# The gathers of a step wait until the last gather of the step before them has landed

**Profiler page.** How to read it: one execution, slowest core, us unless ns; L and a number is a source line. 1 busy time by engine, 2 the same in 40 slices (tenths; PEclk the granted TensorE clock), 3 DMA queues, 4 the chain that set the end, 5 groups by cost and what they waited for, 6 DMA issues and landing times.

```text
span 3704.7 us, 32387 instructions
## 1 busy us (share of the span) xinstructions
PE 3304.3 (89%) x7952; PEld 1476.1 (40%) x7952; DVE 2673.6 (72%) x6852; ACT 2380.5 (64%) x3795; POOL 1891.1 (51%) x1861
## 2 busy tenths in 40 slices
PE   6897999999999999999999999999999999994625
PEld 3333444444444444444444444444444444442212
DVE  2025887868787787869777787878777786878761
ACT  3335676767767676667767676667767776565443
POOL 0014564665555564655556465655556465555541
PEclk8998999999999999999999999999999999997858
DMA  2314243433444244434534244434434344232312
GB/s 108 134 51 169 59 156 101 158 97 114 144 135 133 72 152 110 154 90 130 145 118 150 61 163 109 133 107 135 145 91 148 88 158 113 88 96 57 80 34 46
DMA packets 131020, 419.70 MB, mean 113 GB/s; under 512 B 55696, under 2 KB 55952, under 8 KB 106128
## 3 DMA queue, kind: packets, MB, share of 16 engines
q0 software_dynamic: 91136, 202.10, 21.4%
q1 hardware_dynamic: 39696, 215.53, 16.1%
HBM read 281.18 MB, written 136.31 MB: 113 GB/s over the span
## 4 chain that ended last, share of the span: by engine, by line
PE 35%; DVE 19%; POOL 18%; issue 11%; ACT 10%; DMA 6%; ACTq 0%; DVEq 0%; POOLq 0%; SPq 0%
POOL v L396 16%; PE gen_ps L818 14%; PE gen_ps L809 13%; PE conv_ps L847 7%; DVE u L735 5%; DMA u<-marked_rows,chosen 4%; DVE idx L633 4%; DVE top L616 3%; DVE ce L558 3%; ACT away L447 2%; DVE h L743 2%; ACT hot L454 2%; POOL u L403 2%; ACT score L523 2%; ACT z L476 1%
## 5 line engine op out<-in xcount | busy, mean ns | idle before, releaser
L396 POOL DMA_INDIRECT v<-gram_rows,cell x1280 | 1300.3, 1016 | 1154.4 <-DVE cell L639 788.6
L847 PE MATMUL conv_ps<-xh,wc 128*128 128x512 f32 x3072 | 1346.5, 594 | 58.7 <-ACT xa L494 58.3
L809 PE MATMUL gen_ps<-ct,dt 128*128 128x512 f32 x2048 | 956.7, 619 | 62.1 <-ACT ct L437 32.9
L818 PE MATMUL gen_ps<-dn,z 128*128 128x512 f32 x2048 | 907.4, 599 | 37.1 <-ACT h L487 19.8
L847 PEld LDWEIGHTS conv_ps<-xh,wc 128*128 128x128 f32 x3072 | 575.9, 189 | 800.4 <-issue 799.8
L403 POOL DMA_INDIRECT u<-marked_rows,chosen x512 | 525.7, 1027 | 410.3 <-DVE chosen L643 259.3
L809 PEld LDWEIGHTS gen_ps<-ct,dt 128*128 128x128 f32 x2048 | 397.2, 199 | 540.0 <-issue 500.3
L818 PEld LDWEIGHTS gen_ps<-dn,z 128*128 128x128 f32 x2048 | 390.6, 192 | 520.0 <-issue 482.5
L616 DVE MAX8 top<-score 128x8 f32<-128x512 f32 x640 | 414.3, 688 | 252.0 <-ACT score L523 236.7
L735 DVE SCALAR_TENSOR_TENSOR u<-u,nl 128x512 f32<-128x512 f32 x768 | 530.1, 747 | 81.9 <-DMA u<-marked_rows,chosen 78.7
L523 ACT ACTIVATE score<-h 128x512 f32<-128x512 f32 x640 | 375.8, 602 | 255.3 <-DVE top L616 197.1
(11 more groups left out here) (96 smaller groups left out, 1542.4 us busy)
## 6 DMA issues: line engine op xcount, KB each, us to landing
xh<-x_skewed SPq DMA_DIRECT2D x128, 585.0 KB, 3.9
xa<-x_pairs SPq DMA_DIRECT2D x64, 1024.0 KB, 8.0
y_rows<-xa SPq DMA_DIRECT2D x64, 1024.0 KB, 11.0
y_rows<-rb POOLq DMA_DIRECT2D x64, 1024.0 KB, 8.6
v<-gram_rows,cell POOLq DMA_INDIRECT x1280, 2.3
u<-marked_rows,chosen POOLq DMA_INDIRECT x512, 5.4
dn<-atoms SPq DMA_DIRECT2D x1, 2048.0 KB, 8.0
gram_rows<-u SPq DMA_DIRECT2D x4, 256.0 KB, 2.0
```

What stands on the lines that cost most here:

```text
L396: pool.indirect_dma_start(v[:, g, k - 1, j, t:t + 1], None, cells, bass.IndirectOffsetOnAxis(ap=cell[:, g, k // (KMAX - 1), j, t:t + 1], a ...
L809: last = pe.matmul(to[:], dt_[:, a, d, :], ct[:, a, :], start=(a == 0), stop=(a == NA - 1))
L818: last = pe.matmul(to[:], z[:, t % 2, d // PATCH, d % PATCH, :], dn[:, d, :], start=(d == 0), stop=(d == ND - 1))
L847: last = pe.matmul(conv_ps[:, n], wc[:, m, :], xh[:, c % RING, n * CP + row:n * CP + row + CP, tap:tap + W], start=(m == 0), stop=(m == NT ...
```

**Timings so far.**

| what | before |
|---|---|
| time, median of 3 runs | 3705.24 us (3702.84 to 3707.73) |
| time of the profiled execution, its span | 3706.54 us, 3704.7 us |
| TensorE (PE) busy | 3304.3 us, 89% |
| VectorE (DVE) busy | 2673.6 us, 72% |
| ScalarE (ACT) busy | 2380.5 us, 64% |
| GpSimd (POOL) busy | 1891.1 us, 51% |
| mean granted TensorE clock | 0.948 |
| chain that ended last | PE 35%, DVE 19%, POOL 18%, issue 11%, ACT 10%, DMA 6% |
| gathers of cells (L396) | 1280, 1016 ns each; 2.3 us from issue to landing |
| gathers of rows (L403) | 512, 1027 ns each; 5.4 us from issue to landing |

**Reference program.**

```python
x = x + conv3x3(_gn(x), weight)
X = patches(_gn(x))                     # 1024 numbers a patch, 1024 patches an image
h = h_bar = D.T @ X                     # D: 512 atoms of length 1
for k in range(5):
    index = argmax(abs(h * ~mask))      # the next atom of each patch
    # one more row of the triangular factor L, from cells of G = D.T @ D
    # new coefficients x_stack from L
    h = h_bar - x_stack @ G[I]          # takes whole rows of G
x = x + unpatch(D @ coeffs)
```

**Change tried.** Before it issues a unit's gathers, GpSimd waits for the semaphore of the last gather of the unit in front: that of the row gather of tile 3 where the unit gathers rows, that of all last cell gathers where k is 4. No gather is added or dropped, and their order is kept.

```diff
+            def settle(img, g, k):
+
+                if k < KMAX - 1:
+                    pool.wait_ge(row_loaded[g][T - 1], at(img, 16 * (KMAX - 1), 16 * (k + 1)))
+                else:
+                    pool.wait_ge(v_last[g], at(img, 16 * T * k, 16 * T * k))
+
...
+            gathered = []
+
...
                 for n, (back, g, k) in enumerate(UNITS):
                     if here[back]:
+                        if gathered:
+                            settle(*gathered[-1])
+                        gathered.append((i - back, g, k))
                         gather(i - back, g, k)
                     for what in ADD_PLAN.get(n, ()):
                         if here[2]:
```

**Forecast.** It took a loop from TensorE through gathers, VectorE and ScalarE back to bound the period, with GpSimd's gather issue partly on the path. Of 6 us delay, 3 to 3.5 over 16 periods gave 50 us: 3755 us, range 3718 to 3805.

**After the run.** Run time went up by 1.7%.

| what | before | after |
|---|---|---|
| time, median | 3705.97 us (8 runs) | 3769.69 us (8 runs) |
| span of the profiled execution | 3704.7 us | 3762.9 us |
| mean granted TensorE clock | 0.948 | 0.947 |
| VectorE (DVE), GpSimd (POOL) busy | 2673.6, 1891.1 us | 2671.3, 1884.6 us |

The ratio of the times is 1.0171, with a 95% interval from 1.0160 to 1.0182: the change costs 63.7 us, 1.7%. Neither the clock nor any engine's work explains it. It is all in waits.

A forecast was written before the change was run, and what follows sets the result against it.

The forecast's parts named there:

- Unit 3 late by 4.5 to 5 us: GpSimd's start of unit 3, held until unit 2's last row lands at 1947.4 us: 4.5 us late, 5 if that landing moves.
- Unit 4 late by another 1.3 us, 6 in all: Unit 4 waits for a cell gather's landing, some 1.3 us more; the rows VectorE awaits come about 6 us later.
- Other places have slack: At the other added waits GpSimd waits for VectorE anyway, so no cost was counted there.
- 3 to 3.5 of the 6 us reach the end: Per period, part of the delay vanishes in VectorE's score waits and ScalarE's backlog; 3 to 3.5 us remain, 50 us over 16.
- The way to the other side: Delay goes wholly into score waits, rows land faster, saving 2.5 us in half the periods: 3685 us; chance of faster 0.05.

**Why the prediction was right, and where its terms were off.**

A unit is one step of the pursuit for one group of patches, the units of a period are counted here from 0, in the order of `UNITS`, and times within a period run from the first gather of unit 1. Unit 2 gathers 4 times cells and 4 times rows, unit 3 behind it 16 times cells, unit 4 then 8 times cells and 4 times rows. A period has ten of the added waits, one before each unit. The prediction gave 3755 us with a range of 3718 to 3805; measured were 3769.69 us, 63.7 us over the kernel before where 50 were forecast.

**Main cause.** The added waits for landings put off GpSimd's gathers for unit 4, which VectorE needs next: they start 5.4 us late with the change (4.9 us counted from the start of unit 1, and 0.48 us by which unit 1 itself starts later). VectorE's next search ends 4.1 us later, and each of 16 periods grows by 4.04 us, from 210.05 to 214.09: 64.6 us. The largest piece of that lateness is the one that was forecast, and it is shown: GpSimd may not issue the 16 cell gathers of unit 3 until the last row gather of unit 2 has landed, which takes 6.6 to 9.8 us while 2 MB of picture stores are under way and 3.5 to 3.8 us when SyncE holds them. This wait alone is enough for most of the loss: the kernel with it and none of the nine others took 3753.79 us, 46 us more than without any. But the nine others without it took 3751.42 us, 44 us more, so it isn't the only way to lose that much. Both ways end at the same place, 1.6 MB of picture loads by SyncE that unit 4's gathers meet when they are late. With these loads held until unit 4's rows had landed, and counted over the kernel before with the same hold (3690.47 us), the nine waits cost 9 us and all ten 45 us (3699.58 and 3735.22 us): there the wait before unit 3 is worth 36 us.

**Unit 3 late by 4.5 to 5 us.** The step was right for the period that was read (5.2 us), too large for the mean (3.8 us). The prediction took over the landing of one period of the kernel before, 11.5 us; with the change it took 8.2 us in the mean. It does come late because of the stores: when SyncE held them back, GpSimd did not wait for it any more. That it is late was not the whole loss: with the stores held in both kernels, the change still cost 52 us (3759.85 against 3707.95 us).

**Unit 4 late by another 1.3 us, 6 in all.** The 1.3 us stand for the landing of unit 3's last cell gather, for which unit 4 waits. (The prediction read unit 4's start one gather too early, at 1962.46 instead of 1963.71 us; the term of 1.3 us does not hang on it.) Measured 1.1 more and 4.9 in all from the start of unit 1. What was missed is the 0.48 us by which each added wait on GpSimd puts off the next gather even where it has nothing to wait for, so that unit 1 itself starts later. With it the lateness is 5.4 us. "Other places have slack" was wrong by that much.

**3 to 3.5 of the 6 us reach the end.** This term was too small: 4.04 of 5.4 did. VectorE's waits for scores, named as a place where the delay could vanish, stayed as they were (144.2 us before and 142.6 after in 2400 us, which are some 11 periods). What gave way were VectorE's waits for gathered rows, 59.1 us before and 19.9 after in the same 2400 us, while its waits for cells rose by 86.7 us. The forecast had those rows come 6 us later one for one. That the time came within 15 us of the forecast is in part luck: the share that reached the end was set by transfers that the forecast did not have.

**The way to the other side.** The delay was to go wholly into the waits for scores, which did not change, and rows were to land sooner. This second half came true: rows landed sooner (median 5.4 us before, 4.6 after), and most of VectorE's wait for them went. But the gathers had been put off by more than that gave back.

**Not foreseen:** that the steps interact through a transfer of another engine. Before the change the second of unit 4's four row gathers goes out 1.1 to 2.0 us ahead of 1.6 MB of picture loads, and 1.3 to 1.9 us of lateness cost it most of that lead or all of it. All waits but the one before unit 3, for which a model of added delays gave 5 to 20 us, cost 44 us; with those loads held until the rows had landed, 9 us remained, against a kernel before with the same hold. Part of that difference may be slack that the hold creates, since the kernel before gained 3.5 us a period at unit 4's rows by it and only 1.16 us at the end; how much was not separated. Nor was the 0.48 us of the extra wait run by itself.

The Trainium skill, DMA: Bandwidth & Descriptors, section "Anatomy of one DMA — SWDGE (gpsimd) path", gives a DMA of this path about 2.0 us of fixed cost, most of it the confirmation that the last byte has landed, and the bytes over 436 GB/s on top. The trace agrees for cell gathers (2.2 us at the least, 2.3 in the median); for a row gather of 256 KB the formula gives an estimate of 2.6 us, and the traces have 3.2 at the least, some 8.2 beside the loads and up to 9.8 beside the stores with the change (11.7 without).

The same page of the Trainium skill, DMA: Bandwidth & Descriptors, section "SWDGE vs HWDGE vs iDMA", says that gathers of GpSimd and transfers of SyncE feed different queues of the same DMA engines, which take turns. That they share the engines agrees with the landings that grew from some 3.4 to 8.3 us; no run here shows the turns themselves.

**What to carry to other kernels.**

A wait for a landing costs what the landing takes in the traffic of that moment, not what it takes alone: read from the trace who else is moving data when it is due. Before two delays are added up, look for a fixed event downstream; here a big transfer swallowed further delay once the first had missed it, and a lead of a few tenths of a microsecond decided over 3 us. Where a trace shows gathers waiting beside a bulk load that nobody needs yet, holding the load is the thing to try: it made the kernel before 0.5% faster (3690.47 us).

**What the runs showed of the hardware.**

An added wait on GpSimd, with a second wait on the gather behind it, moved the start of that gather from 0.27 to 0.75 us after the result it needs, also where the first wait had been satisfied long before.

Of two row gathers of 256 KB in the same kernel, that with the wait before unit 4 alone, the one issued 0.60 us ahead of a bulk load of 1.6 MB was used 5.2 us after its issue, the one issued 0.34 us ahead only after 8.1 us.
